# Wide attention issued pair by pair with two bank pairs for scores, and narrow weights loaded inside the feed-forward stage

**Profiler page.** The page is one execution under the profiler, slowest core; times in us unless marked ns, Lnnn a source line. Parts: engine busy times, 40 slices in busy tenths (PEclk is TensorE's granted clock), DMA queues, the critical chain, the costliest instruction groups (busy, mean ns, idle before and its releaser), DMA issues.

```text
span 3611.0 us, 38848 instructions
## 1 busy us (share of the span) xinstructions
PE 3419.9 (95%) x15478; PEld 1418.8 (39%) x15478; DVE 1909.7 (53%) x2246; ACT 1483.3 (41%) x2023; POOL 677.3 (19%) x420
## 2 busy tenths in 40 slices
PE   8999999999999999999996899999998999989997
PEld 3334343433334343434443333333333545633332
DVE  3656556565656566661222666666661222556663
ACT  3443434344444535331110555556552112326553
POOL 2433333343333433330000000000000000000000
PEclk9999999999999999999997999999999999979999
DMA  3000000000100000002000000000003000000000
GB/s 109 19 15 15 19 15 15 21 17 21 33 18 15 21 12 15 15 1 57 0 0 24 1 1 1 21 10 5 1 1 80 1 0 23 1 5 5 5 1 30
DMA packets 43554, 60.49 MB, mean 17 GB/s; under 512 B 7408, under 2 KB 31216, under 8 KB 43376
## 3 DMA queue, kind: packets, MB, share of 16 engines
q1 hardware_dynamic: 43376, 58.02, 5.5%
HBM read 55.39 MB, written 2.62 MB: 16 GB/s over the span
## 4 chain that ended last, share of the span: by engine, by line
PE 89%; DVE 5%; issue 3%; ACT 2%; DMA 1%; SPq 1%; POOL 0%; ACTq 0%; DVEq 0%; POOLq 0%
PE bank L463 9%; PE bank L551 9%; PE bank L1033 6%; PE bank L673 5%; PE bank L348 5%; PE bank L1485 4%; PE bank L609 4%; PE bank L958 4%; PE bank L975 4%; PE bank L1487 4%; PE bank L1151 3%; PE bank L612 3%; DVE heads L990 3%; PE bank L644 2%; PE bank L1086 2%
## 5 line engine op out<-in xcount | busy, mean ns | idle before, releaser
L990 DVE TENSOR_REDUCE heads<-bank 128x2 f32<-128x1024 f32 x480 | 587.5, 1224 | 426.9 <-PE bank L975 425.7
L500 DVE TENSOR_REDUCE heads<-bank 128x2 f32<-128x1024 f32 x320 | 390.9, 1222 | 534.9 <-PE bank L488 531.2
L522 ACT ACTIVATE probs<-bank 128x1024 f32<-128x1024 f32 x320 | 327.6, 1024 | 425.8 <-PE bank L468 423.0
L535 POOL TENSOR_TENSOR heads<-heads,probs 128x1024 f32<-128x1024 f32 x160 | 381.2, 2382 | 254.8 <-ACT probs L522 252.2
L463 PE MATMUL bank<-heads 64*128 64x512 f32 x1280 | 361.3, 641 | 0.9 <-ACT probs L522 0.9
L551 PE MATMUL bank<-probs,values 128*64 128x512 f32 x1280 | 345.2, 618 | 0.2 <-ACT probs L522 0.2
L531 POOL TENSOR_TENSOR heads<-probs 128x1024 f32<-128x1024 f32 x80 | 193.1, 2413 | 749.2 <-ACT probs L522 749.2
L958 PE MATMUL bank<-heads 32*128 32x512 f32 x1920 | 306.5, 624 | 5.9 <-ACT weights L1003 3.0
L580 DVE RECIPROCAL rec<-ox 128x128 f32<-128x128 f32 x320 | 280.1, 917 | 7.7 <-ACT ox L573 7.7
L1003 ACT ACTIVATE weights<-bank 128x1024 f32<-128x1024 f32 x238 | 230.6, 1021 | 114.5 <-PE bank L958 113.9
L975 PE MATMUL bank<-heads 32*128 32x512 bf16 x960 | 191.7, 396 | 62.8 <-DVE heads L990 57.9
(11 more groups left out here) (202 smaller groups left out, 4819.2 us busy)
## 6 DMA issues: line engine op xcount, KB each, us to landing
heads<-in_wqk SPq DMA_DIRECT2D x40, 320.0 KB, 2.8
heads<-in_wqk SPq DMA_DIRECT2D x40, 256.0 KB, 2.6
ctx_in<-in_ctx SPq DMA_DIRECT2D x12, 384.0 KB, 3.7
weights<-in_L_xattn_wo SPq DMA_DIRECT2D x2, 1600.0 KB, 11.1
x_res<-in_x SPq DMA_DIRECT2D x4, 640.0 KB, 11.9
out<-x_res SPq DMA_DIRECT2D x1, 2560.0 KB, 8.7
weights<-in_L_xattn_w_ff SPq DMA_DIRECT2D x1, 1600.0 KB, 13.2
weights<-in_L_xattn_ff_w SPq DMA_DIRECT2D x1, 1600.0 KB, 14.5
```

The lines of the kernel that those rows point to most:

```text
L500: nc.vector.tensor_reduce(v["negm"][:, U % 2, qb, :].rearrange("p (g k) -> p g k", g=2)[:, :, 0], M.ROWS[:, :, :], AX.X, ALU.max, negate=T ...
L522: nc.scalar.activation(v["probs"][:, kb, :, :], M.COLS[:, :, :], ACT.Exp, scale=float(r.work[n][0].prm["dh"]) ** -0.5).then_inc(r.sem("exp ...
L535: nc.gpsimd.tensor_tensor(ps, ps, pr[:, k, :, :], ALU.add).then_inc(r.sem("part"), 1)
L990: nc.vector.tensor_reduce(v["negm"][:, tile, qb, 64 * half:64 * half + 64].rearrange("p (g k) -> p g k", g=2)[:, :, at], M.ROWS4[:, :, :], ...
```

**Old kernel.**

| what | value |
|---|---|
| three runs | 3609.6, 3612.92, 3615.88 us; median 3612.92 |
| profiled execution | 3612.91 us, its span 3611.0 us |
| mean granted TensorE clock | 0.977 |
| TensorE busy over the span | 3419.9 us (95%) |
| VectorE, ScalarE, GpSimd busy | 1909.7 (53%), 1483.3 (41%), 677.3 us (19%) |
| stretch 60 to 1500 us (wide stage): TensorE busy | 1439.48 of 1440.00 us, clock 1.00 |
| the same stretch: VectorE, ScalarE, GpSimd | 868.34, 634.28, 532.75 us |
| stretch 1900 to 2000 us: TensorE busy | 65.20 of 100.00 us, clock 0.73 |
| one row-maximum reduction (L500), one exponential (L522) | 1222 ns, 1024 ns |

**Reference program.**

```python
DIM, HEADS, DHEAD, CTX_DIM, DFF = (320, 20, 64, 192, 1280)
def cross_attention(x, ctx, wq, wk, wv, wo, bo):
    q = einsum('bne,ef->bnf', x, wq).reshape(B, N, HEADS, DHEAD)...
    k, v = ...                                    # from ctx
    scores = einsum('bhnd,bhmd->bhnm', q, k) * SCALE
    attn = softmax(scores, axis=-1)
    out = einsum('bhnm,bhmd->bhnd', attn, v)
    return einsum('bnf,fe->bne', out, wo) + bo
...
x = cross_attention(layer_norm(x, g1, be1), layer_norm(x, g1, be1), ...) + x   # wide, self
x = cross_attention(layer_norm(x, g2, be2), context, ...) + x                  # wide, cross
x = geglu_ff(layer_norm(x, g3, be3), w_ff1, b_ff1, w_ff2, b_ff2) + x           # feed-forward
# second block: narrow self attention, narrow cross attention, feed-forward
```

**Change tried.** In the wide stage all four steps of a pair's scores are issued first, alternating between two bank pairs (COLS[kb % 2]), with the row products of the next pair between them. Then come projections, outputs, values or transposes, and at the end of the pair all four value products together, with the denominators right behind. ROWS takes the third bank pair. The value product has no bank of its own any more: it takes a turn in the list of banks, which has two entries (XB) in place of three. The bfloat16 copies of Q and K are cast from the float32 copies in SBUF, not from the bank. The narrow last slice of the values is computed over 128 rows, with zeros below. Between the feed-forward stage and the narrow stage, the queue loads the narrow weights after the last first-layer product (a_ps) instead of after the last output, and TensorE and ScalarE don't wait for that output at the start of the narrow stage; the bias row goes to another place.

```diff
         self.PJ = self.bank[0:2]
         self.SM = self.bank[2:4]
         self.ST = self.bank[4:6]
-        self.ROWS = self.pair[1]
-        self.COLS = self.pair[0]
-        self.WOB = self.pair[2][:, 0, :]
-        self.WX = [self.pair[2][:, 1, :]] + self.bank[6:8]
+        self.COLS = self.pair[0:2]
+        self.ROWS = self.pair[2]
         self.OB = self.bank[6]
         self.TR = self.bank[7]
         self.ROWS4 = self.pair[2]
...
                 v["psum"] = M.heads[:, 0:2048].rearrange("p (s g n) -> p s g n", s=2, g=2)
-                v["QT"] = M.heads[:, 2048:3584].rearrange("p (s n) -> p s n", s=3)
-                v["KT"] = M.heads[:, 3584:5120].rearrange("p (s n) -> p s n", s=3)
+                v["QT"] = M.heads[:, 2048:3072].rearrange("p (s n) -> p s n", s=2)
+                v["KT"] = M.heads[:, 3072:4096].rearrange("p (s n) -> p s n", s=2)
                 v["QB"] = M.heads[:, 5120:5632].bitcast(BF16).rearrange("p (s n) -> p s n", s=2)
                 v["KB"] = M.heads[:, 5632:6144].bitcast(BF16).rearrange("p (s n) -> p s n", s=2)
                 v["wqk"] = [M.heads[:, a:a + (2 + nk) * P].rearrange("p (c f) -> p c f", f=P) for a in (6144, 6784)]
                 v["negm"] = M.heads[:, 7424:8448].rearrange("p (s q k) -> p s q k", s=2, q=TB)
                 v["V"] = M.values[:, 0:5120].rearrange("p (t h d) -> p t h d", t=TB, h=HEADS)
-                v["OT"] = [M.mixed[:, c * N:c * N + N] for c in range(10)] + [M.heads[:, 8448 + c * N:8448 + c * N + N] for c in range(3)]
+                v["OT"] = [M.mixed[:, c * N:c * N + N] for c in range(10)] + [M.heads[:, a:a + N] for a in (4096, 4608, 8448, 8960, 9472)]
...
-            v["bo"] = M.weights[:, 10496:10816] if s.index == 4 else M.bo_row[:, :]
+            v["bo"] = {3: M.heads[:, 9216:9536], 4: M.weights[:, 10496:10816], 7: M.weights[:, 10496:10816]}[s.index]
...
-            if s.index != 4:
-                start(sp, s, s.first - (B if s.index == 7 else 0))
+            if s.index == 3:
+                sp.wait_ge(stages[2].sem("a_ps"), after(B - 1, NF, NF))
+            elif s.index == 7:
+                start(sp, s, s.first - B)
+            elif s.index != 4:
+                start(sp, s, s.first)
             p, v, n = s.prm, V[s.name], 0
...
     class WideRun(Turns):
...
+                if now if u < 8 else new:
                     w, m = ((u + 2) % 10, n if u < 8 else n + 1)
                     items += [(f"Q{w}", m), (f"K{w}", m)]
...
+                if u in (1, 2, 3, 4) and old:
+                    items += [(f"y{u - 1}", n - 1)]
+                if u in (5, 6) and now:
+                    items += [(f"V2_{2 * u - 10}", n), (f"V2_{2 * u - 9}", n)]
+                if u == 7 and new:
+                if u in (8, 9) and new:
+                    items += [(f"V0_{2 * u - 16}", n + 1), (f"V1_{2 * u - 16}", n + 1)]
+                if new if u == 9 else now:
+                    items += [(f"negm{(u + 1) % 10}", n + 1 if u == 9 else n)]
+                if u == 7 and new:
+                    items += [("T2", n + 1)] + ([("C0", n + 1), ("C1", n + 1)] if self.cross[n + 1] else [])
+                if u in (8, 9) and new:
+                    items += [(f"V0_{2 * u - 15}", n + 1), (f"V1_{2 * u - 15}", n + 1)]
+                if now:
+                    items += [(f"mix{u}", n), (f"den{u}", n)]
...
+        def w_scores(pe, r, n, u, kb):
+
+            v, U = n_view(r, n), 10 * n + u
+            cols = M.COLS[kb % 2]
+            r.wait(pe, "exp", 4 * U + kb - 1)
             for g in range(2):
                 strip = slice(64 * g, 64 * g + 64)
+                nc.tensor.matmul(cols[:, g, :], v["KT"][strip, U % 2, kb * P:kb * P + P], v["QT"][strip, U % 2, :], start=True, stop=False)
+
+        def w_subtract(pe, r, n, u, kb):
+
+            v, U = n_view(r, n), 10 * n + u
             if kb == 0:
                 r.wait_out(pe, f"negm{u}", n)
             for g in range(2):
                 strip = slice(64 * g, 64 * g + 64)
+                last = nc.tensor.matmul(M.COLS[kb % 2][:, g, :], M.sel[strip, :], M.nmT[strip, U % 2, :], start=False, stop=True)
             last.then_inc(r.sem("cols"), 1)
 
+        def w_rows_pe(pe, r, U, qb):
+
+            if not 0 <= U < 10 * r.N:
                 return
+            v = n_view(r, U // 10)
             if qb == 0:
+                r.wait(pe, "cast", 2 * U + 2)
             r.wait(pe, "max", 4 * U + qb)
             for g in range(2):
                 strip = slice(64 * g, 64 * g + 64)
                 last = nc.tensor.matmul(M.ROWS[:, g, :], v["QB"][strip, U % 2, qb * P:qb * P + P], v["KB"][strip, U % 2, :], start=True, stop=True)
             last.then_inc(r.sem("rows"), 1)
 
...
+        def w_exp_act(act, r, n, u, kb):
+
+            v, U = n_view(r, n), 10 * n + u
+            if U:
+                r.wait_full(act, f"mix{(U - 1) % 10}", (U - 1) // 10)
             r.wait(act, "part", 3 * (U - 1) + (1, 1, 2, 3)[kb])
+            r.wait(act, "cols", 4 * U + kb + 1)
+            nc.scalar.activation(v["probs"][:, kb, :, :], M.COLS[kb % 2][:, :, :], ACT.Exp, scale=float(r.work[n][0].prm["dh"]) ** -0.5).then_inc(r.sem("exp"), 1)
...
+        def w_mix_pe(pe, r, n, u):
+
+            v, item, U = n_view(r, n), f"mix{u}", 10 * n + u
+            bank = r.bank_of(item, n)
+            r.wait_free(pe, item, n)
+            for kb in range(TB):
+                if u == 0:
+                    r.wait_out(pe, f"V1_{kb}", n)
+                if u == 8:
+                    r.wait_out(pe, f"V2_{kb}", n)
+                r.wait(pe, "exp", 4 * U + kb + 1)
+                for g in range(2):
+                    last = nc.tensor.matmul(bank[64 * g:64 * g + 64, :], v["V"][:, kb, 2 * u + g, :], v["probs"][:, kb, g, :], start=kb == 0, stop=kb == TB - 1)
+            last.then_inc(r.full(item, n), 1)
 
         def w_mix_act(act, r, n, u):
+            v, item, U = n_view(r, n), f"mix{u}", 10 * n + u
+            if U >= SLOTS:
+                r.wait_full(act, "y3", (U - SLOTS) // 10)
+            r.wait_full(act, item, n)
+            nc.scalar.copy(v["OT"][U % SLOTS], r.bank_of(item, n)[:, :]).then_inc(r.free(item, n), 1)
 
...
         def w_QK_act(act, r, n, u, which):
             v, item, U = n_view(r, n), f"{which}{u}", 10 * n + u
+            r.wait(act, "cols", 4 * (U - 1))
+            r.wait(act, "rows", 4 * (U - 1))
             r.wait_full(act, item, n)
-            r.wait(act, "cols", 4 * (U - 2))
-            r.wait(act, "rows", 4 * (U - 1))
-            nc.scalar.copy(v[which + "T"][:, U % 3, :], r.bank_of(item, n)[:, :])
-            nc.scalar.copy(v[which + "B"][:, U % 2, :], r.bank_of(item, n)[:, :]).then_inc(r.free(item, n), 1)
+            nc.scalar.copy(v[which + "T"][:, U % 2, :], r.bank_of(item, n)[:, :]).then_inc(r.free(item, n), 1)
+            r.wait_out(act, item, n)
+            nc.scalar.copy(v[which + "B"][:, U % 2, :], v[which + "T"][:, U % 2, :]).then_inc(r.sem("cast"), 1)
...
+        def w_V2_pe(pe, r, n, t):
+
             s, v, item = r.work[n][0], n_view(r, n), f"V2_{t}"
             kT, tt, wv, c = kvT(s), slice(t * P, t * P + P), v["wv"], last_chunk(s)
             r.wait_free(pe, item, n)
+            if t == 0:
+                r.wait(pe, "wv_zero", 2)
+            for e in range(c + 1):
+                last = nc.tensor.matmul(r.bank_of(item, n)[:, 0:256], kT[:, e, tt], wv[:, e, 1024:1280], start=e == 0, stop=e == c)
             last.then_inc(r.full(item, n), 1)
 
         def w_V_act(act, r, n, t, j):
             v, item = n_view(r, n), f"V{j}_{t}"
             nh = 4 if j == 2 else 8
+            if t == 0:
+                r.wait_full(act, "mix9" if j == 2 else "mix7", n - 1)
...
         def wide_pe(pe, r):
             for n in range(-1, r.N + 1):
                 now, new, old = 0 <= n < r.N, n + 1 < r.N, 0 <= n - 1
+                for u in range(10):
+                    U, m, w = 10 * n + u, n if u < 8 else n + 1, (u + 2) % 10
+                    qk = now if u < 8 else new
+
+                    w_rows_pe(pe, r, U + 1, 0)
                     if now:
+                        w_scores(pe, r, n, u, 0)
+                        w_subtract(pe, r, n, u, 0)
+                        w_scores(pe, r, n, u, 1)
+                    w_rows_pe(pe, r, U + 1, 1)
+                    if now:
+                        w_subtract(pe, r, n, u, 1)
+                        w_scores(pe, r, n, u, 2)
+                        w_subtract(pe, r, n, u, 2)
+                    w_rows_pe(pe, r, U + 1, 2)
+                    if now:
+                        w_scores(pe, r, n, u, 3)
+                        w_subtract(pe, r, n, u, 3)
+                    if qk:
+                        w_QK_first(pe, r, m, w)
+                    w_rows_pe(pe, r, U + 1, 3)
+
+                    if qk:
+                        w_QK_rest(pe, r, m, w)
+                    if u in (1, 2, 3, 4) and old:
+                        w_y_pe(pe, r, n - 1, u - 1)
+                    if u in (5, 6) and now:
```

(156 more changed lines are left out.)

89 lines of the change are left out of this document (1 added, 88 removed).

**Predicted.** The prediction took TensorE to bound the wide stage, and summed 3612.9 us + 10 (wide stage slower) - 22 (early narrow weights) = 3601 us, between 3562 and 3645.

**After the run.** Change in run time: -1.8%.

The changed kernel takes 3547.56 us (median of four runs, 3545.49 to 3548.43) against 3612.72 us (four runs, 3609.6 to 3615.88): a ratio of 0.9819, 95% interval 0.9804 to 0.9833. It is faster by 1.8%, about 65 us, a small gain that lies clear of the interval. The profiled execution spans 3543.7 us, 67.3 us less than the 3611.0 us before.

The account below looks back on a forecast made before the run.

Parts of the forecast that it names:

- TensorE bounds the wide stage and the order of issue is what counts: Wide stage: TensorE busy 1439.48 of 1440.00 us; what it loses between products of different tiling depends on issue order.
- the new order saves 0.7 to 0.8 us a pair, 60 us: Wide stage: tiling changes lose 0.23 us per step, four times a pair before, once after; plus projections, over 80 pairs.
- the list of two banks costs 70 us: Wide stage: a product needing the bank just ended waits 0.8 to 1.2 us, little covered by transposes; 70 us in all.
- the pairs that make values: Wide stage, bank waits: about 2 us for each of these 16 pairs.
- those with input transposes: Wide stage, bank waits: 2 us in each of the 8 pairs with transposes.
- the 56 others: Wide stage, bank waits: 0.3 to 0.7 us in each pair making no values and having no transposes.
- the third row product: Wide stage: it waits for a reduction of 1.22 us, costing 0.2 us a pair.
- the wide stage would be 10 us slower in sum: Wide stage: saving of some 60 us against bank waits of 70 us, so about 10 us slower.
- the early weights take away the 18.3 us and 22 us in all: Narrow stage start: TensorE's 18.33 us weight wait goes, with a few us at half clock and of column loads; 22 us less.
- The opposite way: Wide stage: bank waits pile up to 1.8 us a pair instead of 0.9, about 3650 us; chance of slower 0.32.

**Why the prediction was wrong.**

**Cause of the outcome.** The kernel lost 65 us, from 3612.72 to 3547.56 us, in two almost equal parts. With the early loading of the narrow weights alone it took 3581.92 us, with the new order of the wide stage alone 3582.13 us, against 3610.15 us: 28 us each. The 9 us that both together gave beyond that lie within what identical stages and executions differ by, and are otherwise open. The first part removes a wait for weights of 18.3 us and a stretch at a lower granted clock. The second lets products of one tiling follow one another, which is worth 88 us over the 80 pairs, of which 58 us are given back, mostly in waits for banks.

**The forecast and its distance.** 3601 us was forecast, between 3562 and 3645; the measured 3547.56 us lies below that. Between the two profiled executions the wide stage gave 40 us more than forecast (29.6 us faster instead of 10 us slower), the start of the narrow stage 8.5 us more (30.5 instead of 22), and the stages behind 7 us that no term had. That the kernel would be faster came true, but by half: it rested on the narrow weights alone, and the wide stage was expected to lose.

**That TensorE bounds the wide stage and the order of issue is what counts: right.** Its waits in the stage were 3.8 us of 1545 before. When a transpose was put ahead of each value product in 56 pairs, with the same products, a pair without waits grew by 0.86 us in transposes and value products, 48 us over 56 pairs, and the kernel by 86 us in all; the rest came with waits for banks. The Trainium skill, TensorEngine Tiling (Array Packing), Key Properties, says that changing the tiling mode drains TensorE; the traces agree, with row products at 0.31 us ahead of another tiling and 0.22 us ahead of their own, and value products at 1.01 to 1.05 us against 0.87 us.

**That the new order saves 0.7 to 0.8 us a pair, 60 us: the step that failed, on the low side.** It was 87.7 us, 1.1 us a pair. The term that was missing is the score product. The prediction had no term for it, as if its 0.96 us were its own duration. It is 0.86 us when a product of the same tiling runs ahead of it, and 0.96 us when TensorE comes to it out of another tiling or out of a wait; before, each of the 320 came out of another tiling, now the third of a pair follows a short wait and the others do not. That is 24.7 us, not in the sum at all. The profile shows what the 0.10 us is. Before, the loads of the scores' weights (PEld) start with the product itself:

```profile
659.26 0.30 PEld L463 LDWEIGHTS bank<-heads 64*128 64x128 f32 x4 [0.85 <-ACT probs L522]
659.26 1.13 PE L463 MATMUL bank<-heads 64*128 64x512 f32 x4
```

After, they start with the short product ahead (at 573.01, beside the subtraction) and the scores follow at 573.23:

```profile
573.01 0.41 PEld L465 LDWEIGHTS bank<-heads 64*128 64x128 f32 x4 [0.33 <-issue]
573.23 1.02 PE L465 MATMUL bank<-heads 64*128 64x512 f32 x4
```

That the load before waited for an exponential, as its row says, isn't the reason: 185 of the 320 loads before waited for nothing that the profile shows, and they too start with the product, which takes 0.96 us.

The other terms of the saving went both ways. The value products gave 37.7 us where 34 were counted (three steps of 0.14 us a pair). The row products gave only 7.1 us where three steps of 0.09 us a pair, 22 us, were counted: before, just 200 of the 320 stood ahead of another tiling, since the others had a projection of their own tiling behind them, at 0.22 us, and 80 still stand ahead of one. The products between the steps gave 18.2 us where 4 to 8 were counted: the first products of Q and K 7.0, the narrow slice of the values 7.0, the outputs 4.2. Value products were taken at 0.91 us at best, from one row ahead of the denominators; four in a row take 0.87. It is the same blind spot as with the scores: the cheapest form of a product didn't occur in the old order, so no row of it showed the floor.

**That the list of two banks costs 70 us: too high, and added up wrongly.** The losses were 58 us. The forecast's own terms make 81 to 103 us, not 70: 32 for the pairs that make values, 16 for those with input transposes, 17 to 39 for the 56 others, 16 for the third row product. With that sum the wide stage would have been forecast 21 to 43 us slower, farther from the outcome; the slip brought the number nearer. Measured, the 16 pairs that make values were well priced, with 28.5 us of waits, 1.8 us each where 2 were forecast. The 8 with input transposes lost about 1.3 us each, not 2. The 56 others waited 4.9 us in all, 0.1 us a pair where 0.3 to 0.7 had been counted, and this is the largest miss of the term. Waits for row maxima made 4.3 us, not 16. Not in the forecast were the 7.7 us at the subtraction, where the third score product of a pair is held up by an exponential.

**That the wide stage would be 10 us slower in sum: wrong, it is 29 us faster.** It was the difference of two terms of 60 and 70 us, off by 28 and 12 us in opposite directions; the difference changed its sign.

**That the early weights take away the 18.3 us and 22 us in all: right, and low.** 60 us behind the first narrow projection it was 30.5 us, both in the changed kernel and in the kernel with that part alone. The first projection came 23.8 us nearer; the other 6.7 us came in the 60 us behind it, where the granted clock had been 0.70 for 50 us and is 0.83 now. A few microseconds were put down for this; the slow stretch reached farther behind the wait than they covered.

**The last 7 us.** They fall in stages that the change doesn't touch, 2.4 us of them ahead of the first outputs of the second feed-forward stage. From the start of the last outputs of the second feed-forward stage to the end it took 594.2 us before and 589.4 after, and 591.3 and 591.0 us with either part alone, with the same instructions. The granted clock differs there: before, three stretches of 50 us stand at 0.93, 0.83 and 0.80, after, two at 0.78 and 0.85, and all others but the last at 1.00. Why it falls differently from one execution to the next stays open.

**The opposite way** (waits of banks piling up to 3650 us) didn't happen, but with one bank pair for scores the kernel took 3870.88 us in one run, with 270.5 us of waits for exponentials: the order stands or falls with what TensorE can do while ScalarE works.

**What to carry to other kernels.**

On a TensorE that is busy without a gap, compare the distances between starts of the same product in different neighbourhoods: the difference is what a regrouping by tiling can give back, and it has two parts, the short pause before the change and the weight load that isn't hidden behind it. The floor may be absent from the old order; estimate it from a product of the same size that does have a neighbour of its own tiling. Before grouping, count what lies between a product and the engine that must free its bank: here, with the early weights in both kernels, the second bank pair for scores turned a loss of 260 us into a gain of 65. And look at what a stage's first load waits for; waiting for the last reader of the memory instead of the stage's last output was worth as much as the whole reordering.

**What the runs showed of the hardware that was not expected.**

VectorE's multiplication of the outputs by the reciprocals has the same shape before and after, yet took 2769 ns on average before and 844 ns after (groups between 60 and 1500 us of the kernel before and of the changed one):

```profile
L586 DVE TENSOR_TENSOR mixed<-mixed,rec 128x512 f32<-128x512 f32 x57 | 157.8, 2769 | 0.0
```

```profile
L583 DVE TENSOR_TENSOR mixed<-mixed,rec 128x512 f32<-128x512 f32 x50 | 42.2, 844 | 1.7
```

In both kernels nearly every one of them starts while GpSimd adds up exponentials, and ends 0.55 us after that addition (0.545 to 0.555 us, in 77 of 80 cases before and 79 of 80 after). What differs is when it starts: 0.11 us into the addition before, mostly about 2.06 us into it after. One of each:

```profile
609.12 2.40 POOL L531 TENSOR_TENSOR heads<-probs 128x1024 f32<-128x1024 f32 x1 [7.71 <-ACT probs L522]
609.23 2.84 DVE L586 TENSOR_TENSOR mixed<-mixed,rec 128x512 f32<-128x512 f32 x1
```

```profile
93.57 4.78 POOL L534 TENSOR_TENSOR heads<-heads,probs 128x1024 f32<-128x1024 f32 x2
98.06 0.84 DVE L583 TENSOR_TENSOR mixed<-mixed,rec 128x512 f32<-128x512 f32 x1
```

(The first POOL row of the changed kernel merges two additions; the second of them runs from 96.00 to 98.36 us.) Where the multiplication started first, in the kernel before, it took 0.68 us and the addition 2.77 instead of 2.40:

```profile
89.32 0.68 DVE L586 TENSOR_TENSOR mixed<-mixed,rec 128x512 f32<-128x512 f32 x1
89.51 2.77 POOL L531 TENSOR_TENSOR heads<-probs 128x1024 f32<-128x1024 f32 x1 [8.02 <-ACT probs L522]
```

So the multiplication took 0.68 us when nothing was ahead of it, and most of the 2.84 us looks like a wait that the profile counts as busy time. That fits the Trainium skill, SBUF — State Buffer, "SBUF: two separate sides", which says that a VectorE operation with two SBUF inputs and a GpSimd operation that reads SBUF exclude each other for a whole instruction, and that the one that starts first goes first. VectorE's busy time fell by 165 us, 148 of them in these multiplications of the wide stage, without any effect on the end, as TensorE hardly waited for it. No run took the GpSimd additions away to try the exclusion by itself.
